# A transformer layer on eight cores: the first stage regrouped into slots of one chunk

### What is the reference?

```python
def attn(h, Wq, Wk, Wv, Wo):                 # h: (2, 4096, 2048), rank 64, 16 heads of 128
    qf, kf = h @ Wq.T, h @ Wk.T              # (2, 4096, 64)
    scores = einsum('hr,bir,bjr->bhij', ones(16, 64), qf, kf)   # the same for every head
    attn = softmax(scores, axis=-1)
    v = heads(h @ Wv.T)
    return merge(einsum('bhij,bhjd->bhid', attn, v)) @ Wo.T

def ffn(x, W1, W2, W3):                      # hidden size 8192
    hidden = silu(x @ W1.T) * (x @ W3.T)
    return fwht(hidden) @ W2.T               # Walsh-Hadamard transform, normalised

x = x + attn(layernorm(x), ...)
x = x + ffn(layernorm(x), ...)
```

### Which lines change?

The three programs of the stage are written in slots of one chunk. ScalarE computes rstd for two chunks at a time and runs its normalisation two slots, its copies of transposes four slots and its copies of K and Q up to ten slots behind the statistics. VectorE takes one row maximum per slot, eleven slots behind; it normalises chunk 31 too, which ScalarE did. TensorE issues a group's scores one or two at a time between transposes, one group later than before. The waits on semaphores are the same in kind.

```diff
--- before.py
+++ after.py
@@ -280,11 +280,12 @@
                 e.wait_ge(s_out[k], 16 * 8)
 
         def act_program(e):
-            def rs(jc):
-                e.wait_ge(s_mv, jc + 1)
-                e.activation(lnv[:, jc:jc + 1], mv[:, jc, 1:2], AF.Ln, bias=eps_t[:, :]).then_inc(s_rs, 1)
-                e.wait_ge(s_rs, 2 * jc + 1)
-                e.activation(rstd[:, jc:jc + 1], lnv[:, jc:jc + 1], AF.Exp, scale=-0.5).then_inc(s_rs, 1)
+            def rs(b):
+                two = slice(2 * b, 2 * b + 2)
+                e.wait_ge(s_mv, 2 * b + 2)
+                e.activation(lnv[:, two], mv[:, two, 1], AF.Ln, bias=eps_t[:, :]).then_inc(s_rs, 1)
+                e.wait_ge(s_rs, 2 * b + 1)
+                e.activation(rstd[:, two], lnv[:, two], AF.Exp, scale=-0.5).then_inc(s_rs, 1)
 
             def norm_act(jc):
                 e.wait_ge(s_nmr, jc // 2 + 1)
@@ -309,18 +310,15 @@
                 e.copy(kf[0:64, g * 512:(g + 1) * 512], bank[4][64:128, :]).then_inc(s_kf, 1)
 
             e.wait_ge(s_cst, N_CST)
-            for jc in range(NJ):
-                rs(jc)
-                if jc >= 1 and (jc - 1) % 2 == 1:
-                    norm_act(jc - 1)
-                if jc >= 2:
-                    t_evict(jc - 2)
-                if jc % 4 == 2 and jc >= 4:
-                    kf_evict(jc // 4 - 1)
-            norm_act(NJ - 1)
-            t_evict(NJ - 2)
-            t_evict(NJ - 1)
-            kf_evict(NG - 1)
+            for slot in range(2, NJ + 7):
+                if slot % 2 == 0 and slot <= NJ:
+                    rs((slot - 2) // 2)
+                if slot % 2 == 1 and 3 <= slot < NJ:
+                    norm_act(slot - 2)
+                if 4 <= slot < NJ + 4:
+                    t_evict(slot - 4)
+                if slot % 4 == 2 and slot >= 10:
+                    kf_evict((slot - 10) // 4)
 
             for hf in range(2):
                 if hf == 1:
@@ -400,14 +398,15 @@
                 e.bn_aggr(mv[:, jc, :], bn[jc % 2][:, :, :]).then_inc(s_mv, 1)
 
             def norm(jc):
-                e.wait_ge(s_rs, 2 * jc + 2)
-                if jc % 2 == 0:
-                    yv = y_tok[:, :, jc, :]
-                    e.tensor_scalar(yv, yv, mv[:, jc, 0:1], rstd[:, jc:jc + 1],
-                                    ALU.subtract, ALU.mult).then_inc(s_nmD, 1)
-                else:
-                    e.scalar_tensor_tensor(nmr[:, jc:jc + 1], mv[:, jc, 0:1], -1.0,
-                                           rstd[:, jc:jc + 1], ALU.mult, ALU.mult).then_inc(s_nmr, 1)
+                e.wait_ge(s_rs, 2 * (jc // 2) + 2)
+                yv = y_tok[:, :, jc, :]
+                e.tensor_scalar(yv, yv, mv[:, jc, 0:1], rstd[:, jc:jc + 1],
+                                ALU.subtract, ALU.mult).then_inc(s_nmD, 1)
+
+            def neg_mean(jc):
+                e.wait_ge(s_rs, 2 * (jc // 2) + 2)
+                e.scalar_tensor_tensor(nmr[:, jc:jc + 1], mv[:, jc, 0:1], -1.0,
+                                       rstd[:, jc:jc + 1], ALU.mult, ALU.mult).then_inc(s_nmr, 1)
 
             def row_max(n, ic, g, b):
                 e.wait_ge(s_S, n + 1)
@@ -435,18 +434,19 @@
                 e.wait_ge(s_l, hf + 1)
                 e.reciprocal(linv[:, 4 * hf:4 * hf + 4], bank[4][:, 0:4]).then_inc(s_linv, 1)
 
-            for jc in range(NJ):
-                stats(jc)
-                if jc >= 1:
-                    norm(jc - 1)
-                if jc % 4 == 3 and jc >= 4:
-                    for ic in range(4):
-                        n = 4 * (jc // 4 - 1) + ic
-                        row_max(n, ic, jc // 4 - 1, 5 + n % 3)
-            norm(NJ - 1)
-            for ic in range(4):
-                n = 4 * (NG - 1) + ic
-                row_max(n, ic, NG - 1, 5 + n % 3)
+            for slot in range(NJ + 11):
+                if slot < NJ:
+                    stats(slot)
+                if slot % 2 == 0 and 2 <= slot < NJ:
+                    neg_mean(slot - 1)
+                    norm(slot - 2)
+                if slot == NJ:
+                    norm(NJ - 2)
+                    norm(NJ - 1)
+                if slot >= 11:
+                    g, ic = divmod(slot - 11, 4)
+                    n = 4 * g + ic
+                    row_max(n, ic, g, 5 + n % 3)
             max_row(0, 4)
             for k in range(8):
                 for m in range(4 * k, 4 * k + 4):
@@ -502,8 +502,8 @@
                 return y_tok[:, dc // 4, jc, (dc % 4) * 128:(dc % 4 + 1) * 128]
 
             def transposes(jc):
-                if jc % 2 == 0:
-                    e.wait_ge(s_nmD, jc // 2 + 1)
+                if jc % 2 == 0 or jc == NJ - 1:
+                    e.wait_ge(s_nmD, (jc + 1) // 2 + 1)
                 else:
                     e.wait_ge(s_nmA, jc // 2 + 1)
                 for h in range(2):
@@ -529,13 +529,13 @@
                 e.matmul(bank[b], qf[0:64, ii * 128:(ii + 1) * 128], kf[0:64, j * 512:(j + 1) * 512],
                          start=True, stop=True).then_inc(s_S, 1)
 
-            def scores0(g):
-                e.wait_ge(s_kf, kf_count(g))
-                for ic in range(4):
-                    n = 4 * g + ic
-                    if n >= 3:
-                        e.wait_ge(s_rm, n - 2)
-                    score(n, ic, g, 5 + n % 3)
+            def score0(g, ic):
+                n = 4 * g + ic
+                if ic == 0:
+                    e.wait_ge(s_kf, kf_count(g))
+                if n >= 3:
+                    e.wait_ge(s_rm, n - 2)
+                score(n, ic, g, 5 + n % 3)
 
             def max_transpose(hf, b):
                 e.wait_ge(s_mb, 2 * hf + 2)
@@ -563,13 +563,21 @@
             e.wait_ge(s_idt, 48)
             for jc in range(NJ):
                 transposes(jc)
+                if jc % 4 == 0 and jc >= 8:
+                    score0(jc // 4 - 2, 0)
+                    score0(jc // 4 - 2, 1)
+                if jc % 4 == 1 and jc >= 8:
+                    score0(jc // 4 - 2, 2)
                 if jc % 4 == 1 and jc >= 4:
                     kq(jc // 4 - 1)
-                if jc % 4 == 2 and jc >= 4:
-                    scores0(jc // 4 - 1)
+                if jc % 4 == 2 and jc >= 8:
+                    score0(jc // 4 - 2, 3)
+            for ic in range(3):
+                score0(NG - 2, ic)
             kq(NG - 1)
-            scores0(NG - 1)
-            e.wait_ge(s_kf, kf_count(NG - 1))
+            score0(NG - 2, 3)
+            for ic in range(4):
+                score0(NG - 1, ic)
             max_transpose(0, 4)
 
             for hf in range(2):
```

### Where does the old version spend its time?

One profiled execution on the slowest core, in us unless ns is written; L12 is line 12 of the kernel. 1 busy time (PEld: TensorE's weight loads), 2 busy tenths in 40 slices (PEclk: granted clock), 3 DMA queues, 4 the chain that ended last, 5 costly groups with the idle time before them and its releaser, 6 DMA issues.

```text
span 2100.7 us, 23477 instructions; the slowest of 8 cores (2095.0 to 2100.7 us)
## 1 busy us (share of the span) xinstructions
PE 1957.2 (93%) x9187; PEld 906.5 (43%) x9368; DVE 364.2 (17%) x523; ACT 402.2 (19%) x588; POOL 136.7 (7%) x249
## 2 busy tenths in 40 slices
PE   3555999999999999999999999999996999999999
PEld 2333444444444444444444444444442344444444
DVE  6663170500044101010010100100100000000000
ACT  4664303111111211111111111111111730000000
POOL 4000000000100000000000000000001001010100
PEclk8666999999999999999999999999998999999999
DMA  9920000845272688777777877877879238192740
GB/s 147 159 27 1 1 1 1 147 92 107 50 192 116 77 100 96 96 90 91 99 88 90 99 88 91 99 91 89 97 94 109 48 81 160 44 167 70 129 108 25
DMA packets 69865, 186.71 MB, mean 89 GB/s; under 512 B 7680, under 2 KB 24064, under 8 KB 67200
## 3 DMA queue, kind: packets, MB, share of 16 engines
q0 software_dynamic: 47568, 134.76, 42.3%
q1 hardware_dynamic: 17584, 42.05, 16.4%
q10 hardware_dynamic: 4608, 8.39, 1.1%
HBM read 286.36 MB, written 16.78 MB: 144 GB/s over the span
## 4 chain that ended last, share of the span: by engine, by line
PE 91%; DMA 3%; issue 2%; ACT 2%; DVE 2%; POOL 0%; DVEq 0%; ACTq 0%; SPq 0%; POOLq 0%
PE pp L720 21%; PE pp L685 21%; PE pp L676 21%; PE pp L601 8%; PE pp L654 5%; PE pp L630 5%; PE pp L591 3%; PE pp L524 2%; PE pp L696 1%; PE pp L665 1%; DMA arena<-xT 1%; PE pp L514 1%; DVE bn L398 1%; ACT arena L302 1%; ACT arena L292 1%
## 5 line engine op out<-in xcount | busy, mean ns | idle before, releaser
L676 PE MATMUL pp<-arena 128*128 128x512 bf16 x2007 | 460.0, 379 | 2.2
L685 PE MATMUL pp<-arena 128*128 128x512 bf16 x2007 | 460.0, 379 | 2.2
L720 PE MATMUL pp<-arena 128*128 128x512 bf16 x2007 | 450.9, 380 | 3.1 <-ACT arena L380 0.7
L720 PEld LDWEIGHTS pp<-arena 128*128 128x128 bf16 x2048 | 196.3, 98 | 252.5 <-issue 25.9
L685 PEld LDWEIGHTS pp<-arena 128*128 128x128 bf16 x2048 | 200.4, 98 | 241.6
L676 PEld LDWEIGHTS pp<-arena 128*128 128x128 bf16 x2048 | 200.3, 98 | 241.4
L492 DVE TENSOR_TENSOR arena<-arena,pp 128x512 bf16<-128x512 bf16 x128 | 88.0, 687 | 821.0 <-PE pp L685 808.1
L362 ACT ACTIVATE arena<-pp 128x512 bf16<-128x512 f32 x128 | 76.4, 597 | 764.0 <-PE pp L676 745.5
L601 PE MATMUL pp<-arena 128*128 128x512 bf16 x751 | 166.6, 379 | 1.0 <-issue 0.2
L514 PE MATMUL pp<-idt_t,arena 128*128 128x128 bf16 x512 | 52.5, 289 | 94.1 <-ACT arena L292 76.5
L601 PEld LDWEIGHTS pp<-arena 128*128 128x128 bf16 x768 | 74.5, 98 | 91.6 <-issue 3.4
(11 more groups left out here) (57 smaller groups left out, 759.4 us busy)
## 6 DMA issues: line engine op xcount, KB each, us to landing
arena<-w1H POOLq DMA_DIRECT2D x64, 512.0 KB, 5.6
arena<-w3H POOLq DMA_DIRECT2D x64, 512.0 KB, 5.6
arena<-w2H POOLq DMA_DIRECT2D x64, 512.0 KB, 7.4
arena<-xT POOLq DMA_DIRECT2D x32, 512.0 KB, 51.2
arena<-arena SPq DMA_DIRECT2D x128, 128.0 KB, 9.7
arena<-wvH POOLq DMA_DIRECT2D x16, 512.0 KB, 5.2
arena<-woH POOLq DMA_DIRECT2D x4, 2048.0 KB, 25.2
arena<-xT SPq DMA_DIRECT2D x8, 1024.0 KB, 5.9
```

The source lines that it names most:

```text
L676: mm = e.matmul(bank[u % 2], w1_sb[a % 4][:, c, :], y2[:, c, tt * 512:(tt + 1) * 512], start=(c == 0), stop=(c == 15))
L685: mm = e.matmul(bank[2 + u % 2], w3_sb[a % 4][:, c, :], y2[:, c, tt * 512:(tt + 1) * 512], start=(c == 0), stop=(c == 15))
L720: mm = e.matmul(bank[4 * (p % 2) + tc], hp[:, b, (4 * tg + tc) * 128:(4 * tg + tc + 1) * 128], w2_sb[q % 16][:, b % 4, :], start=(b == 0), ...
```

### How long did it take before?

| | before |
|---|---|
| time, median of 3 runs | 2102.14 us (2101.77 to 2102.56) |
| profiled execution | 2102.24 us; slowest core's span 2100.7 us |
| spans of the eight cores | 2095.0 to 2100.7 us |
| PE busy over the span | 1957.2 us (93%) |
| DVE, ACT busy | 364.2 us (17%), 402.2 us (19%) |
| PE in the first four of 40 slices | 3, 5, 5, 5 tenths, then 9 almost throughout |
| granted PE clock in the first four slices | 0.8, 0.6, 0.6, 0.6 |

### Did it help?

New time over old: 0.9744, so faster.

The changed kernel takes 2043.95 us (median of four runs), the kernel before 2101.95 us beside it: 58.0 us less, a ratio of medians of 0.972. The ratio over all runs is 0.9744 with a 95% interval of 0.9722 to 0.9766; it also weighs the one run of the four that took 2060.38 us.

A forecast was written before the change was run, and what follows sets the result against it. The prediction took a ring of waits per four chunks to bound the first stage; 10 us to first data, VectorE's 120.65 us, 15 us added and the tail end it at 165 instead of 207.5 us: 2060 us, range 2046 to 2077.

The forecast's parts named there:

- ring of waits between the engines: First 207.5 us: waits closing once per four chunks; in 140 us VectorE waits 49.2 us, TensorE 60.1 us; should open.
- VectorE's stop at the maxima: First stage: VectorE stops at four row maxima, so its next statistics, rstd, normalisation, transposes, K and next scores come late.
- The sum: First stage: data at about 10 us, last normalisation at 145 instead of 189.2 us, then the tail: 165 us, gain about 42.
- Both terms: Up to the last normalisation: VectorE's 120.65 us of work, plus 15 us for semaphore hops, ScalarE's load and load waits.
- the loads of x do not bind: First stage: DMA share falls to 0.46 at 110 to 120 us, then nothing, while the stage lasts until 207.52 us.
- The tail of 18.3 + 2 us: After the last normalisation: last transposes, K, scores and maxima stay near 18.3 us, plus some 2 us for lagging maxima.
- the forecast's way to a slower kernel: First stage: fixed order closes a ring per chunk pair, slot stays about 5.8 us, tail 5 us longer: 2107 us; slower 0.03.

### Why was the prediction right in kind, and where it failed?

**The main cause.** Engines run their programs in order, and two of them stood at an instruction whose input another engine had not made yet, with ready work behind it. VectorE stood at a group's row maxima (49 us of 140), ScalarE at the copy of K out of PSUM (32.5 us at K and Q). The change places both later in their programs, when the input is there. With these two moves alone in the old kernel (scores and maxima spread out one at a time, eleven chunks behind; K's copy two chunks later) the time went from 2102.47 to 2050.64 us; the whole change gave 2043.95 us against 2101.95. So 51.8 of 58.0 us are these two moves. One stretch of the kernel before shows both stalls:

```profile
132.31 0.74 DVE L406 TENSOR_SCALAR arena<-arena,mv,rstd 128x2048 bf16<-128x2048 bf16 x1
...
135.02 3.80 PE L524 MATMUL pp<-arena 128*128 128x512 bf16 x15 [0.22 <-issue]
...
138.91 0.58 ACT L309 CAST arena<-pp 64x512 bf16<-64x512 f32 x1 [4.42 <-PE pp L524]
...
140.22 2.48 DVE L414 TENSOR_REDUCE mx<-pp 128x1 f32<-128x512 f32 x4 [7.17 <-PE pp L529]
142.63 2.46 DVE L398 BATCH_NORM_STATS2 bn<-arena 128x6 f32<-128x512 bf16 x4
```

All chunks had landed by 120 us (the DMA share is 0.00 from 120 to 130 us), so VectorE could have taken the next statistics at 133 us; it took them at 142.63, behind maxima that waited 7.17 us. The Trainium skill's page "PSUM — Partial Sum Buffer", section "Engine vs sequencer instructions", states that the queues of ScalarE and VectorE are strictly first in, first out; these rows agree.

TensorE's granted clock does not account for this: with K's copy put early again in the changed kernel it was 0.70 in 50 to 120 us, against 0.71, and about 20 of the 58 us were lost.

**That a ring of waits between the engines held the stage, that it would open, and that the kernel would end earlier by what the stage gains: right.** The next stage starts 57.3 us earlier (150.18 instead of 207.52 us), and the rest of the span differs by under 1 us.

**That VectorE's stop at the maxima was what closed the ring: half of it.** With only the scores and maxima spread, the wait for scores before the last statistics went, and the kernel took 2083.45 us, 18.5 us less. The stall moved: ScalarE waited 41.9 us at the copies of K and Q, and VectorE 40.6 us for the rstd behind them. K's copy was not named as a stall in the forecast, though it stood in the same list of waits with 27.1 us. Moved two chunks later besides, it gave 32.8 us more; put early again in the changed kernel, it cost about 20 us. The gains of the parts do not add up, because either stall covers the other:

| two-chunk lags, rstd in pairs | scores and maxima spread | K's copy late | us |
|---|---|---|---|
| no | no | no | 2102 |
| no | yes | no | 2083 |
| no | yes | yes | 2051 |
| yes | no | no | 2070 |
| yes | yes | no | 2064 |
| yes | yes | yes | 2044 |

The lags (ScalarE's normalisation two chunks behind the statistics, its copies of transposes four), with rstd for two chunks at a time, are worth 32 us while both stalls are there, 20 us with one and 7 us with none. What of this is the lag, what the pairs, and what the normalisation of chunk 31 moved to VectorE was not separated, nor was K's copy late without the spread tried.

**The sum: too much time from VectorE's first data to the last normalisation.** The forecast of 2060 us took 10 us to the first data, VectorE's 120.65 us of work, and 15 us added for semaphore hops, ScalarE's load and slots that wait for loads: the last normalisation at 145 us. The first data were there at 9.66 us, and the last normalisation started at 128.7 and ended at 129.50 us: 119.8 us instead of 135.65. In the changed kernel (columns of the earlier trace rows, VectorE is the third number after the stretch):

```profile
9.66:129.50 119.84, 80.86 (x594) 51.49 (x602) 109.76 (x214) 98.13 (x114) 16.35 (x22) 0.81 1.01 140
129.50:150.18 20.68, 14.16 (x75) 6.37 (x75) 7.74 (x15) 7.08 (x9) 0.00 (x0) 0.83 0.00 1
```

Both terms were too large. VectorE's work in that stretch is 109.76 us: the forecast's 120.65 us also held 3.6 us before the first data (VectorE fills constants there) and the work behind the last normalisation (7.74 us in the changed kernel, nearly all of it the last eleven maxima), which belongs to the tail. And VectorE stood idle for 10.1 us, not 15, of which 6.1 us were waits for loads, the last of them until 53.74 us. Without the 15 us the forecast would have been 2045 us, 1 us from the measured time, but only by luck: some 11 us of work too many would have stood for 10 us of idle time.

**That the loads of x do not bind: right from 53.74 us on.** Until then the chain that ended last runs over a load. Afterwards VectorE works almost without a pause, 66.95 us of the 70 from 50 to 120 us, and takes 3.7 us per chunk where it took 5.7 to 5.8 us.

**The tail of 18.3 + 2 us from the last normalisation to the next stage: right in size, partly by luck.** From the start of the last normalisation, about 128.7 us, to the start of the next stage are 21.5 us, in which the remaining K, scores and eleven maxima still wait for each other (VectorE waits 11.6 us for scores there). Two groups' K matmuls lie in it where it was one, but they take 4.70 us each instead of 5.97 us: the granted clock is 0.83 from 129.50 to 150.18 us, and was 0.61 from 190 to 207.52 us.

**That the fixed lags could close a new ring, the forecast's way to a slower kernel: not here, but the margin is less than one slot.** With the maxima ten slots behind instead of eleven, VectorE waited 2.75 us in each of six groups and the kernel took 2060.19 us.

**What binds the stage now.** From 53.74 us to the last normalisation it is VectorE's work: with a second, unused maximum per block, 14.3 us of work before the last statistics, the last normalisation came 11.9 us and the next stage 14.3 us later, and the kernel took 2059.84 us, 16 us more.

### What carries over to other kernels?

In a pipeline of in-order engines, look in the list of waits for every instruction that stands for something slow while ready work is behind it, and place it as many chunks later as its producer needs; all of them together, since removing one alone shifts the wait to the next (here 18.5 us for one, 51.8 us for two). Check the lag by one step less: if it costs a wait per group, the lag is just enough. When the waits are gone, size the stage by the busiest engine's own work, but count only what it does between its first data and the step at which the tail begins, and add its waits for loads; here that is 109.8 us of work and 10.1 us of idle time.

### What did the runs show of the hardware?

TensorE's granted clock in this stage does not follow the pace of the kernel. In 50 to 120 us it was 0.63 in the kernel before, 0.82 with the two moves alone, and 0.71 in the changed kernel, the fastest of the three (columns of the earlier trace rows, the clock is third from the end):

```profile
50.00:120.00 70.00, 45.94 (x351) 27.96 (x355) 64.42 (x126) 61.80 (x88) 0.00 (x0) 0.82 1.09 149
```

```profile
50.00:120.00 70.00, 56.30 (x383) 33.09 (x386) 66.95 (x131) 63.20 (x72) 0.00 (x0) 0.71 1.08 147
```

The first is the kernel with the two moves, the second the changed one. Sixteen transposes take 1.06 us in some places of the changed kernel and 1.86 to 1.92 us in others. That this costs nothing while VectorE is the bound is likely, as VectorE is busy 66.95 of 70 us, but no run changed the clock alone. TensorE's busy time (56.30 against 45.94 us for 9% more matmuls) says little about its load.
